# Rounded upper parts of five weights: loaded with a cast by GpSimd instead of copied by ScalarE

### What is the reference?

```python
def layer0(x, adj, ...):                      # per graph: 128 nodes, 256 features, 8 heads
    nx = ln(x, ln1_g, ln1_b)
    q, k, v = nx @ wq + bq, nx @ wk + bk, nx @ wv + bv
    bias = where(adj > 0, 0.1 * adj * adj, -inf)
    attn = softmax(q @ k.T / sqrt(32) + bias)
    x1 = x + (attn @ v) @ wo + bo
    return x1 + gelu(ln(x1, ln2_g, ln2_b) @ w1 + b1) @ w2 + b2   # w1 256x1024, w2 1024x256

def hop_layer(x, adj, ...):                   # hwq, hwk, hwv: Wq.T, Wk.T, Wv.T, 256x256 each
    q, k, v = x @ Wq.T + bq, x @ Wk.T + bk, x @ Wv.T + bv
    pros = softmax(where(adj == 0, -16384, q @ k.T))
    z = v
    for _ in range(4):
        z = 0.9 * pros @ z + 0.1 * v
    return norm(x + z) * gamma + beta
```

### What was edited?

GpSimd issues five loads, of w1, w2, hwq, hwk and hwv, straight into the tiles of the upper parts; source and target differ in type, so the transfer rounds. They stand in its list behind `far_edges(1)`. ScalarE's 16 copies go. SyncE still loads the same five weights in fp32, since the lower parts need them, so these 2.75 MB are read twice. The lower parts now wait for the two whole loads of a weight instead of for one copied piece.

```diff
--- before.py
+++ after.py
@@ -170,7 +170,8 @@
         w_loaded = {name: sem(f"{name}_loaded") for name in (*splits, "w1", "w2")}
         ident_zeroed, consts_ready, blank_ready = sem("ident_zeroed"), sem("consts_ready"), sem("blank_ready")
         w_hi_ready, w_split, hop_w_split = sem("w_hi_ready"), sem("w_split"), sem("hop_w_split")
-        mlp_hi_ready, mlp_split = sem("mlp_hi_ready"), sem("mlp_split")
+        hi_loaded = {name: sem(f"{name}_hi_loaded") for name in ("w1", "w2", "hwq", "hwk", "hwv")}
+        mlp_split = sem("mlp_split")
         q_biases_ready = sem("q_biases_ready")
 
         norm_names = ("ln1", "ln2", "final")
@@ -260,6 +261,10 @@
             nc.gpsimd.memset(neg_half[:, :], -0.5).then_inc(consts_ready, 1)
             pool.wait_ge(consts_ready, 2)
 
+            def load_high(name, hi, w):
+
+                nc.gpsimd.dma_start(hi[:, :, :], w.rearrange("(k p) n -> p k n", p=128)).then_inc(hi_loaded[name], 16)
+
             def root(kind, p):
 
                 pool.wait_ge(var_ready[kind], p + 1)
@@ -302,10 +307,10 @@
 
             def hop_split_low(name):
 
-                done = KH * list(splits).index(name)
                 hi, lo = splits[name]
+                pool.wait_ge(hi_loaded[name], 16)
+                pool.wait_ge(w_loaded[name], 16)
                 for k in range(KH):
-                    pool.wait_ge(w_hi_ready, done + k + 1)
                     nc.gpsimd.tensor_tensor(lo[:, k, :], raws[name][:, k, :], f32(hi[:, k, :]), ALU.subtract)\
                         .then_inc(hop_w_split, 1)
 
@@ -358,6 +363,11 @@
             far_edges(0)
             edge_bias(0)
             far_edges(1)
+            load_high("w1", w1_s[0], w1)
+            load_high("w2", w2_s[0], w2)
+            load_high("hwq", splits["hwq"][0], hwq)
+            load_high("hwk", splits["hwk"][0], hwk)
+            load_high("hwv", splits["hwv"][0], hwv)
             root(0, 2)
             residual(0)
             residual(1)
@@ -939,12 +949,6 @@
                     nc.scalar.activation(splits[name][0][:, k, :], raws[name][:, k, :], ACT.Copy)\
                         .then_inc(w_hi_ready, 1)
 
-            def mlp_part_high(i):
-
-                raw, (hi, lo), k = mlp_part(i)
-                act.wait_ge(w_loaded["w1" if i < KH else "w2"], 16)
-                nc.scalar.activation(hi[:, k, :], raw[:, k, :], ACT.Copy).then_inc(mlp_hi_ready, 1)
-
             def input_high(n):
                 if n >= 2:
 
@@ -1028,13 +1032,11 @@
             split_high("wo")
             input_high(1)
             exponentials(0, 0)
-            mlp_part_high(0)
             exponentials(0, 1)
             copy_qk(1, 0)
             copy_qk(1, 1)
             exponentials(0, 2)
             input_high(2)
-            mlp_part_high(1)
             exponentials(0, 3)
             exponentials(1, 0)
             copy_qk(2, 0)
@@ -1059,23 +1061,12 @@
             exponentials(2, 2)
             exponentials(2, 3)
             gelu(0, 0)
-            mlp_part_high(2)
-            split_high("hwq")
-            mlp_part_high(3)
-            mlp_part_high(4)
-            mlp_part_high(5)
             gelu(0, 1)
-            mlp_part_high(6)
             copy_probs(2, 0)
-            mlp_part_high(7)
-            split_high("hwk")
             copy_probs(2, 1)
             copy_probs(2, 2)
             gelu(0, 2)
-            mlp_part_high(8)
-            mlp_part_high(9)
             copy_probs(2, 3)
-            split_high("hwv")
             gelu(0, 3)
             exponentials(3, 0)
             mlp_high(1)
@@ -1199,7 +1190,10 @@
 
             def mlp_part_low(i):
                 raw, (hi, lo), k = mlp_part(i)
-                dve.wait_ge(mlp_hi_ready, i + 1)
+                if i in (0, KH):
+                    name = "w1" if i == 0 else "w2"
+                    dve.wait_ge(hi_loaded[name], 16)
+                    dve.wait_ge(w_loaded[name], 16)
                 nc.vector.tensor_tensor(lo[:, k, :], raw[:, k, :], f32(hi[:, k, :]), ALU.subtract)\
                     .then_inc(mlp_split, 1)
 
```

### Where does the old version spend its time?

One profiled execution on the slowest core, in us unless ns is written; L12 is line 12 of the kernel. 1 busy time (PEld: TensorE's weight loads), 2 busy tenths in 40 slices (PEclk: granted clock), 3 DMA queues, 4 the chain that ended last, 5 costly groups with the idle time before them and its releaser, 6 DMA issues.

```text
span 170.9 us, 5204 instructions; the slowest of 8 cores (170.5 to 170.9 us)
## 1 busy us (share of the span) xinstructions
PE 158.2 (93%) x1924; PEld 145.3 (85%) x1924; DVE 140.2 (82%) x545; ACT 132.2 (77%) x435; POOL 85.0 (50%) x93
## 2 busy tenths in 40 slices
PE   7998798999999999999999999999989998999930
PEld 7997787798899998999998999999978875898720
DVE  2689999999999993999944999763998579797993
ACT  3188999999999998649995379669758899994410
POOL 1129489386491159432750024099470196788132
PEclk9999999999999999999999999999999999999995
DMA  4999720000000000000000000000000000001211
GB/s 147 222 321 323 217 71 4 0 4 2 4 0 0 6 2 0 0 4 2 0 4 0 4 2 0 4 0 0 4 2 4 0 4 2 4 2 35 96 61 61
DMA packets 5689, 6.90 MB, mean 40 GB/s; under 512 B 544, under 2 KB 4896, under 8 KB 5664
## 3 DMA queue, kind: packets, MB, share of 16 engines
q1 hardware_dynamic: 5248, 6.29, 12.1%
q10 hardware_dynamic: 416, 0.28, 0.5%
HBM read 5.52 MB, written 1.05 MB: 38 GB/s over the span
## 4 chain that ended last, share of the span: by engine, by line
PE 57%; DVE 20%; ACT 11%; issue 6%; POOL 4%; POOLq 0%; DVEq 0%; ACTq 0%
PE bank L486 9%; PE bank L628 9%; PE bank L648 7%; ACT probs L979 6%; PE bank L569 6%; PE bank L676 6%; DVE probs L1324 5%; PE bank L444 3%; PE bank L512 3%; PE bank L685 3%; PE bank L505 3%; PE bank L550 3%; POOL probs L320 2%; PE bank L461 2%; PE bank L598 2%
## 5 line engine op out<-in xcount | busy, mean ns | idle before, releaser
L979 ACT ACTIVATE probs<-probs,least 128x128 f32<-128x128 f32 x128 | 49.8, 402 | 1.7 <-DVE least L1324 1.7
L320 POOL TENSOR_TENSOR probs<-probs,shares 128x512 f32<-128x512 f32 x32 | 32.8, 1042 | 33.3 <-DVE shares L1333 33.2
L979 ACT ACTIVATION_READ_ACCUMULATOR probs<-probs,least 128x1 f32 x128 | 25.6, 200 | 0.0
L266 POOL TENSOR_TENSOR rstd<-var_eps,neg_half 128x2 f32<-128x2 f32 x8 | 6.5, 809 | 28.1 <-DVE var_eps L1227 27.9
L1008 ACT ACTIVATE hid<-bank,cols 128x256 f32<-128x256 f32 x32 | 13.5, 475 | 9.0 <-PE bank L628 8.8
L648 PE MATMUL bank<-w_hi,hid_hi 128*128 128x256 f32 x64 | 18.2, 285 | 0.1
L648 PE MATMUL bank<-w_lo,hid_hi 128*128 128x256 f32 x64 | 17.8, 279 | 0.0
L648 PE MATMUL bank<-w_hi,hid_lo 128*128 128x256 f32 x64 | 17.8, 278 | 0.0
L569 PE MATMUL bank<-ident,probs 128*128 128x128 f32 x128 | 17.1, 276 | 0.8 <-POOL probs L320 0.5
L992 ACT ACTIVATE probsT<-bank 128x512 f32<-128x512 f32 x32 | 17.4, 607 | 0.3 <-PE bank L569 0.3
L1014 ACT ACTIVATE raw_mlp<-bank 128x256 f32<-128x256 f32 x32 | 12.0, 389 | 6.5 <-PE bank L676 5.9
(11 more groups left out here) (138 smaller groups left out, 483.6 us busy)
## 6 DMA issues: line engine op xcount, KB each, us to landing
raw_mlp<-w SPq DMA_DIRECT2D x2, 1024.0 KB, 12.2
acts<-x_in SPq DMA_DIRECT2D x4, 256.0 KB, 7.1
out<-acts SPq DMA_DIRECT2D x8, 128.0 KB, 2.0
adj_sb<-adj_in SPq DMA_DIRECT2D x4, 128.0 KB, 7.3
wq_raw<-wq ACTq DMA_DIRECT2D x1, 256.0 KB, 4.5
wk_raw<-wk SPq DMA_DIRECT2D x1, 256.0 KB, 6.8
wv_raw<-wv SPq DMA_DIRECT2D x1, 256.0 KB, 7.2
wo_raw<-wo SPq DMA_DIRECT2D x1, 256.0 KB, 7.8
```

The costliest lines, as they stand in the source:

```text
L320: nc.gpsimd.tensor_tensor(part, part, shares[n % 2][:, r, :, :].unsqueeze(3) .broadcast_to([128, PAIR, KH, N]), ALU.mult).then_inc(normali ...
L979: last = nc.scalar.activation(probs[n % 2][:, j, h, :], probs[n % 2][:, j, h, :], ACT.Exp, scale=-1.0, bias=least[n % 2][:, j, h:h + 1], a ...
```

### How fast was the old version?

| | before |
|---|---|
| median of 3 runs | 172.6 us (172.54 to 172.62) |
| span of the profiled execution | 170.9 us (cores 170.5 to 170.9) |
| PE busy | 158.2 us, 93% |
| DVE busy | 140.2 us, 82% |
| ACT busy | 132.2 us, 77% |
| POOL busy | 85.0 us, 50% |
| chain that ended last | PE 57%, DVE 20%, ACT 11%, issue 6%, POOL 4% |
| ACT copies that make the MLP's hi, L946 | x10, 5.2 us |
| ACT copies that make hwq, hwk, hwv's hi, L939 | x6, 2.2 us (0.7 + 0.7 + 0.8) |
| HBM read, written | 5.52 MB, 1.05 MB |

### What happened to the run time?

New time over old: 1.0256, so slower.

The changed kernel takes 176.95 us (176.93 to 177.06), against 172.57 us for the kernel before on the same chip: 4.4 us slower, ratio 1.0256 with a 95% interval of 1.0240 to 1.0272. The forecast was slower, but by 2.1 us. Executions in which the cores of one die ran at a lower granted clock are left out of every time in this document, which leaves one execution of the kernel with the residual additions moved back.

What follows compares the result with a forecast made beforehand. The prediction took VectorE, full and on the chain, to bound the kernel at the third pair's root: 172.6 + 2.7 of wait - 0.6 of ScalarE gain = 174.7 us, range 171.8 to 179.0 us.

Steps and rivals of the forecast that it cites:

- the root's slack is 3.0 us: Third pair's root on GpSimd: ended at 16.69 us, VectorE took it up at 19.73 us; the five issues stand ahead.
- The length of the issues, 5.8 us as twice SyncE's pace: GpSimd's five load issues ahead of the third pair's root: estimated 5.8 us, against 2.9 us at SyncE's pace.
- The wait that I worked out from it, 2.7 us: VectorE at the third pair's root: root ends at 22.5 us, so VectorE, full and on the chain, waits 2.7 us.
- shifts alike: Behind the third pair's root: residuals, edge bias and first normalisations move by the same lateness; no further cost in the sum.
- ScalarE's copies, which I counted as a gain of 0.6 us when taken away: ScalarE loses 7.4 us of copies, mostly off the path between 48 and 60 us; gain counted as 0.6 us.
- The path to a gain that I named: GpSimd issues in about 2.9 us, inside the slack; ScalarE's freed time closes most early TensorE gaps: 171.8 us; faster at 0.27.
- That the transfers would not decide: Load traffic: 2.75 MB more at 320 GB/s is 8.6 us; the first lower part is only wanted at 31.9 us.

### Why was the prediction wrong in size?

**The main cause.** The kernel got 4.4 us slower because GpSimd's five issues, 4.0 us long, made it late ahead of the root of the third pair's norm. Three prices follow, and they add up: 1.0 us in which VectorE waits for the root (measured with the residual additions emptied: 173.47 us, against 172.46 us for the kernel before and 172.23 us for that kernel with the same additions emptied, so 1.0 to 1.2 us); 2.0 us because GpSimd's two residual additions now run beside VectorE's second pass over that norm, whose two operations take 2.91 instead of 0.87 us, VectorE being without slack there (between the kernel with the additions emptied and the one with TensorE's hole filled lie 2.2 us, 173.47 and 175.64 us); and 1.3 us because TensorE, with nothing to do in the meantime, was granted half its clock from 26 to 32 us (with the hole filled by matmuls on zeros: 175.64 against 176.95 us). 1.0 + 2.0 + 1.3 = 4.3 us.

**That GpSimd's issues stand in the way of the root and that the root's slack is 3.0 us** was right. With GpSimd made late by plain arithmetic and no load at all, the kernel took 175.43 us against 172.54.

**The length of the issues, 5.8 us as twice SyncE's pace**, was too high: they took 4.0 us, 1.4 times SyncE's 2.9 us. Each took 0.7 us for 256 KB and 0.90 to 0.97 us for 1 MB, and w2's 1,024 rows did not stand out. The wait that I worked out from it, 2.7 us, was therefore too high as well: it was 1.0 us. That 1.7 us too many hid part of what the sum left out, 2.0 us for the long pair and 1.3 us for the clock, so that 174.7 us came as near as it did by luck.

**That what stands behind the root "shifts alike"** is the step that failed: it put the moved residual additions at nothing, and they cost 2.0 us. I priced lateness as a shift and did not ask what the shifted work would run beside. Before, the residual additions stood beside VectorE's reads out of PSUM, which they don't disturb (the additions of the bias to the scores took 0.28 us each there, as elsewhere), and beside one subtraction with both inputs in SBUF, which grew from 0.41 to 0.88 us. Moved by 3.65 us they stood beside operations with two inputs in SBUF. Moved on again, to behind the first sweep's normalisations, they stretched the next such pair, from 0.87 to 2.48 us. The Trainium skill has this on the page "SBUF — State Buffer", section "Who interferes with whom": "A DVE instruction with two SBUF inputs contends with a GpSimd instruction that reads SBUF", and with at most one SBUF input, outside the modes that use both ports, it does not. Beside the residual additions the traces agree with that: 2.91, 2.48 and 0.88 us with two inputs in SBUF, 0.28 us with one in PSUM. Beside GpSimd's edge mask, which reads a tile in SBUF too, they do not. In the kernel before the second pass over the second pair's norm ran beside it, all but its last 0.05 us, and took 0.88 us, no longer than elsewhere:

```profile
12.77 1.08 POOL L281 TENSOR_SCALAR edge<-adj_sb 128x256 f32<-128x256 int32 x1
...
13.02 0.88 DVE L1262 SCALAR_TENSOR_TENSOR xn<-xn,rstd,rows 128x256 f32<-128x256 f32 x2
```

So what the experiments show is the price of these additions, an operation of GpSimd with two inputs in SBUF, and not of every read by GpSimd. The price itself stood in the trace of the kernel before, in a later sweep: a subtraction of VectorE in the MLP first alone, then again beside another addition of GpSimd, where it took 1.66 us instead of 0.69.

```profile
52.16 0.69 DVE L1365 TENSOR_TENSOR hid_lo<-hid,hid_hi 128x512 fp32r<-128x512 f32 x1
...
111.96 1.47 POOL L337 TENSOR_TENSOR acts<-acts,rows 128x512 f32<-128x512 f32 x1
112.32 1.66 DVE L1365 TENSOR_TENSOR hid_lo<-hid,hid_hi 128x512 fp32r<-128x512 f32 x1
```

**The clock** was not in the sum at all, and cost 1.3 us. TensorE was idle for 3.0 us between 22.2 and 25.9 us, in two gaps of 1.16 and 1.85 us around 0.66 us of transposes; the granted clock was at 1.00 up to 25 us, 0.79 from 25 to 26 us and 0.50, that is 1.2 GHz, to 32 us. On this stretch TensorE was then what VectorE waited for (1.1 us at the second sweep's values), and so it was on the path. In the kernel with plain arithmetic in GpSimd's way it fell too, for a shorter time. Within the changed kernel the cores differed: four had a mean granted clock of 0.971 to 0.973 and spans of 174.6 to 175.1 us, the other four 0.977 to 0.980 and 173.9 to 174.2 us, and the kernel's time is that of the slowest.

**ScalarE's copies, which I counted as a gain of 0.6 us when taken away**, gave nothing. With the same loads issued 10 us earlier, in idle time of GpSimd, and all copies gone, the kernel took 172.63 us against 172.54. From 48 to 60 us TensorE is busy for 12.00 of 12.00 us with or without them; in the first 32 us VectorE holds the chain, and its own work is unchanged. (Of the two early copies of w1 only one lay in the stretch from 20 to 32 us that I read them into, at 24.54 us; the other began at 18.60 us.) The path to a gain that I named, issues inside the slack and TensorE's early gaps closed for 171.8 us, has thus a first half that can be had; the gaps did not close when ScalarE was freed: from 20 to 32 us TensorE was busy for 10.55 us, against 10.63 us before.

**That the transfers would not decide** was right. 2.88 MB more went through GpSimd's queue, at 224 to 341 GB/s together with SyncE's in the windows from 20 to 32 us, and with the loads issued in GpSimd's idle time (172.63 us) neither the input loads nor the weights came late enough to be seen in the time.

**What stays open.** In the changed kernel VectorE's subtraction ahead of the norm (two operations) took 2.27 us where it took 1.22 us before (2.17 to 2.50 us on the eight cores). With the residual additions moved away or emptied it took 0.76 us, though the issues were the same; with plain arithmetic in place of the loads, 0.82 us. It costs next to nothing, since the step behind it had to wait for the root anyway (it began 0.08 us after the root's end; the wait of 1.0 us is hidden in the longer subtraction and shows as idle time only where the subtraction is short), but why additions that are recorded as starting later should lengthen it was not settled. Nor is it settled why the edge mask, which reads SBUF, left the norm's operations as short as they were.

### What carries over to other kernels?

When something is put into the list of an engine with slack, slack is not the only thing to check: see which of its operations slide beside which of VectorE's, by the operands of both (two inputs in SBUF or one in PSUM), and whether TensorE then stands still and loses its clock. The trace of the kernel before may have the same two kinds of operation side by side somewhere else, and then it has the price. A load that casts takes work off ScalarE only for 0.7 to 0.97 us of GpSimd each, so it belongs into GpSimd's idle time (here 172.63 us instead of 176.95), and it is worth doing only where ScalarE ends last.

### What did the runs show of the hardware?

- GpSimd was occupied for 0.71 to 0.72 us by the issue of a casting load of 256 KB and for 0.90 to 0.97 us by one of 1 MB; SyncE took 0.45 us for wo, of 256 KB, and 0.79 us each for w1 and w2, of 1 MB.
- A norm operation of VectorE that takes 0.48 us took 1.50 us beside a residual addition of GpSimd, and the pair of them ended 0.3 us behind the second addition (23.34 against 23.05 us). GpSimd's own two took 2.76 us instead of 2.53. Beside GpSimd's edge mask, one input in SBUF, the same pair kept its 0.88 us.
- The casting loads moved with the others at up to 341 GB/s over 2 us, and they did not lengthen the norm's pair: it took 0.87 and 0.88 us with them in flight.
